# A two-layer decoder on one core: four hardware loops over groups and steps, written out

### What does this kernel compute?

```python
def reference(x, ctx, mask, ...):
    x = x + L0_attn(layernorm(x))        # 16 heads of 8; hyperbolic distance scores, causal, spike mask
    x = x + L0_xattn(layernorm(x), ctx)  # attention to ctx and to itself, an LSTM over the 64 steps, an MLP of 512
    x = x + L0_ffn(layernorm(x))         # 8 experts of 256, the best one per token, exact gelu
    x = x + L1_attn(layernorm(x))        # fast weights: 16 heads of 64, one inner gradient step per 64 tokens
    x = x + L1_xattn(layernorm(x), ctx)  # self and cross attention, an MLP of 512, three layernorms
    x = x + L1_ffn(layernorm(x))         # 8 experts of 256, the best two per token
    return x
```

### What was edited?

Four `nc.Fori` loops become Python loops, so that each trip's instructions are built once for each trip, with its addresses as constants. The bodies, their waits, the barriers and the order on each engine are the same.

```diff
-        with nc.Fori(0, GROUPS - 2) as g:
+        for g in range(GROUPS - 2):
             first_stage(S, g + 2, g + 1, g)
...
-            with nc.Fori(1, SEQ // LSTM_UNROLL - 1) as i:
+            for i in range(1, SEQ // LSTM_UNROLL - 1):
                 lstm_steps(S, i * LSTM_UNROLL, False, False)
...
-        with nc.Fori(0, GROUPS - 1) as g:
+        for g in range(GROUPS - 1):
             middle_stage(S, g, g + 1)
         middle_stage(S, GROUPS - 1, None)
...
-        with nc.Fori(0, GROUPS - 2) as g:
+        for g in range(GROUPS - 2):
             second_stage(S, g + 2, g + 1, g)
```

### What does the profiler show before the change?

How to read it: one execution, slowest core, us unless ns; L and a number is a source line. 1 busy time by engine, 2 the same in 40 slices (tenths; PEclk the granted TensorE clock), 3 DMA queues, 4 the chain that set the end, 5 groups by cost and what they waited for, 6 DMA issues and landing times. The chain is left out here.

```text
span 2763.6 us, 39791 instructions
## 1 busy us (share of the span) xinstructions
PE 2099.4 (76%) x15161; PEld 1297.9 (47%) x15161; DVE 1638.0 (59%) x3401; ACT 1116.2 (40%) x1915; POOL 675.8 (24%) x424
## 2 busy tenths in 40 slices
PE   2587877778789858687777778686868747878887
PEld 1465655655568734434344444444443424444443
DVE  3688778787435454646363645545464547766763
ACT  2476666677444423232323323232223223344432
POOL 1466554566200011203030302122120300000000
PEclk9777788876799969888888988898988868988999
DMA  2000000000050000000000000000000000000000
GB/s 65 5 4 6 6 6 4 5 3 7 1 140 1 1 1 1 2 0 1 1 1 1 1 1 1 1 0 1 0 0 0 1 8 4 8 15 8 8 4 8
DMA packets 40468, 22.77 MB, mean 8 GB/s; under 512 B 17648, under 2 KB 36896, under 8 KB 40352
## 3 DMA queue, kind: packets, MB, share of 16 engines
q1 hardware_dynamic: 40352, 21.10, 2.9%
HBM read 18.99 MB, written 2.10 MB: 8 GB/s over the span
## 5 line engine op out<-in xcount | busy, mean ns | idle before, releaser
L2292 POOL TENSOR_TENSOR arena<-arena,fw_g 128x1024 f32<-128x1024 f32 x32 | 75.4, 2356 | 655.1 <-DVE arena L2268 655.1
L1876 DVE TENSOR_TENSOR arena<-arena,lower_banks 128x512 f32<-128x512 f32 x96 | 66.1, 688 | 145.1 <-ACT arena L1864 140.7
L2444 DVE TENSOR_TENSOR arena<-arena,lower_banks 128x512 f32<-128x512 f32 x128 | 86.8, 683 | 96.1 <-ACT arena L2435 96.1
L2112 PE MATMUL upper_banks<-arena,fw_A 64*64 64x64 f32 x2048 | 86.8, 256 | 73.8 <-DVE arena L2259 73.8
L426 ACT ACTIVATE arena<-upper_banks 128x512 f32<-128x512 f32 x192 | 107.5, 593 | 84.1 <-PE upper_banks L397 53.3
L2435 ACT ACTIVATE arena<-lower_banks,moe_b 128x512 f32<-128x512 f32 x128 | 87.9, 687 | 122.6 <-PE lower_banks L2425 120.8
L539 POOL TENSOR_TENSOR score_mha<-score_mha,row_max_mha 128x1024 f32<-128x1024 f32 x64 | 121.5, 1904 | 55.8 <-DVE row_max_mha L477 55.8
L397 PE MATMUL upper_banks<-ident,score_mha 128*128 128x128 f32 x512 | 107.5, 356 | 29.5 <-ACT score_mha L523 15.0
L2425 PE MATMUL lower_banks<-c_xT,moe_w 128*128 128x512 f32 x256 | 129.4, 620 | 0.0
L2112 PEld LDWEIGHTS upper_banks<-arena,fw_A 64*64 64x64 f32 x2048 | 82.1, 168 | 95.2 <-issue 95.2
L2451 PE MATMUL upper_banks<-arena,moe_w 128*128 128x512 f32 x256 | 123.9, 598 | 3.7 <-DVE arena L2444 3.7
(11 more groups left out here) (447 smaller groups left out, 5441.5 us busy)
## 6 DMA issues: line engine op xcount, KB each, us to landing
ctx_cur<-in_ctx_dram SPq DMA_DIRECT2D x16, 256.0 KB, 2.9
moe_w<-in_L_ffn_W_dram SPq DMA_DIRECT2D x2, 1024.0 KB
out_dram<-arena SPq DMA_DIRECT2D x8, 256.0 KB, 2.3
arena<-in_mask_Bx1x1xS_ff_dram SPq DMA_DIRECT2D x16, 64.0 KB, 2.7
arena<-in_L_xattn_lstm_w_dram SPq DMA_DIRECT2D x1, 512.0 KB, 4.6
hid_w<-in_L_xattn_ffn_w_dram SPq DMA_DIRECT2D x2, 256.0 KB, 3.0
hid_w<-in_L_xattn_w_dram SPq DMA_DIRECT2D x2, 256.0 KB
fw_q<-in_L_attn_wq_dram SPq DMA_DIRECT2D x1, 512.0 KB
```

What stands on the lines that cost most here:

```text
L2112: mm = nc.tensor.matmul(pair[3][rows, h * TD:(h + 1) * TD], SA[rows, h, :], grad[rows, h * TD:(h + 1) * TD], start=False, stop=(b == 1 and ...
L2444: nc.vector.tensor_tensor(hid, hid, bank(ROW_BANK), ALU.mult).then_inc(S["moe1_scaled"], 1)
```

### What were the times without the change?

| | us |
|---|---|
| median of 3 runs | 2762.8 (2760.71 to 2765.63) |
| the profiled execution | 2765.26 |
| its span, first to last instruction | 2763.6 |
| first loop, 6 trips | 504.8 |
| LSTM loop, 2 trips | 93.6 |
| third loop, 7 trips | 1046.4 |
| fourth loop, 6 trips | 360.7 |

### What was expected?

No engine is full; chains between engines bound the kernel. Gains of 17.4 - 0.15 + 0.3 + 3.1 + 1.9 + 0.5 = 23.0 us, and 2.5 from profile to median, took 2765.26 to 2740 us, range 2734 to 2753.

### Did it help?

Run time went down by 0.89%.

The changed kernel takes 2739.75 us, the median of 4 runs (2737.96 to 2741.31), beside 2764.22 for the kernel before (4 runs, 2760.71 to 2768.31): a ratio of 0.9911, 95% interval 0.9894 to 0.9928, so 20 to 29 us faster. Its profiled execution took 2741.31 us, its span is 2739.6, which is 24.0 less than the span before. The forecast of 2740 us was met, in part by luck: two of its terms were too small, one had the wrong sign, some 3 us were lost where nothing was charged, and these nearly cancelled.

A forecast was written before the change was run, and what follows sets the result against it.

The forecast's parts named there:

- The stalled jumps of the third loop: Third loop: written-out trips take 147.0 us each, gaining 17.4 us on five trips and losing 0.15 on the seventh.
- The plain ends of the first loop: First loop: trips start 0.4 to 0.6 us later than they could; removing its loop ends gains 3.1 us.
- The fourth loop: Fourth loop: ScalarE's table load comes 0.36 us after the release; removing the loop ends gains 1.9 us, between 0 and 2.4.
- The code that must now be fetched: Written-out trips: 125 instruction packets, covered by the block before; nothing charged, at most 5.5 us lost.
- rival 2: Written-out code: PE runs out of instructions and waits for a whole packet each time, slower at 2822 us; chance 0.04.
- The LSTM: Second loop: one jump back, an entry and an exit removed gain 0.5 us, bounds -1.3 and +1.5.
- PE's code for this body is refetched trip after trip: Third loop on PE: jumps back stall about 3.4 us, and later trips fetch about 9 packets each.
- Rival 1: Third loop: PE's stall at a trip's start stays or is given back later; only 5.8 us gained, 2757 us; chance 0.05.
- rival 3: Loop-end shifts are eaten by later waits, third-loop trips cost 147.4 us: 2750 us; chance 0.05.

The follow-up runs named there:

- the last experiment: Changed kernel with each fourth-part stage loading the next stage's ctx into one of two buffers, but the third loop kept a loop: 2713.74 us, ratio 0.9849 to before.
- the first experiment: Only the third loop written out, the three others left as loops, against the kernel before: 2745.05 us, ratio 0.9954.

### Why was the prediction right, step by step?

- **The stalled jumps of the third loop**, 17.55 us with the exit: 20.1. The mechanism held, PE's wait and the trip shrank alike. The mis-sized term is the 147.0 us for a trip: those written out took 146.6 (1026.24 / 7). The first trip of before, from which I took it, was long in that profile (147.10); in the two later ones it took 145.80 and 145.88. How large the gain looks hangs on the five stalls of that profile: with three, as in a later one, some 9 us less were there to remove (890.3 against 899.3 us without the first trip). That the comparison met many was luck.
- **The plain ends of the first loop**, 3.1 us: 3.2. The shift of the first work was as read, and it reached the ends of the stages, in the sum of the six trips at least: 504.4 to 504.8 us in the four profiles of before and of the third loop alone, 500.8 to 501.6 in the four kernels with this loop written out. A single trip scatters by more than its 0.5 us.
- **The fourth loop**, 1.9 us: -0.6, with the wrong sign. The ends seem to have given their part, since the kernel with all but the third loop was 1.3 to 2.3 us shorter there than the profiles of before; 3.8 us went to the ctx loads.
- **The code that must now be fetched**, no charge, bounds to 5.5 us lost: this step failed, and by another way than was weighed. PE never ran out of code (rival 2: no wait of that kind appeared), and 121 packets instead of 88 cost nothing that shows in the third loop and the first: the third took 1026.24 us with six or seven packets in each trip, and 1025.9 to 1028.9 as an unstalled loop with none in trips two to seven. But the load that starts a stage landed later where such a packet fell beside it, and PE's waits for it in the eight stages with ctx came to 6.3 us more (36.7 against 30.4). I had looked for cover in the work of the block before and not at what else was in transfer.
- **The LSTM**, 0.5 us, bounds -1.3 and 1.5: 2.4, outside of them. The upper bound was too narrow by its own rows: 1.3 for the clock (47.45 - 46.19) and 0.5 make 1.8. The second trip's clock was 1.00 instead of 0.96, which the text left open. In the last experiment a written-out trip at 0.96 took 46.61 us and one at 1.00 45.58, each 0.6 to 0.8 under the loop's at the same clock, so the edit itself gives some 1.4 us in two trips instead of the 0.5, and the clock about 1.
- **"PE's code for this body is refetched trip after trip"**: true of that profile, but as a cause too simple. It is refetched when one packet too many falls into a trip, which hangs on where the loop's code lies. Rival 1 falls with PE's wait of 4.8 us in place of 8.6 and with the first experiment, rival 3 with the terms.

The Trainium skill's rule ("Runtime: NRT & Kernel Launch", section "Instruction fetch mechanics"), that a taken branch to a target outside of a window of two pages waits for a fetch, was weighed and set aside. The runs bear that out: trips of 1612 and of 1620 instructions of PE jumped back in 0.21 us and fetched nothing, and both kinds stalled at another place.

The same section of the Trainium skill gives PE a store of 2048 instructions, filled first in, first out in blocks of 256. The traces agree with the 256: 121 packets for the 30,322 matmuls and weight loads and some 800 more records of PE, about 257 to a packet. With eight such blocks, one of them fetched ahead, an estimate from that figure is that a trip with six packets keeps its code and one with a seventh loses its first block, as the counts above have it. How many blocks there are no run here counted.

What stays open: how much faster the changed kernel is depends on how often the kernel before happens to stall. In the first comparison that is 24.5 us; in the later ones, where before had medians of 2756.2 and 2755.9, the changed kernel itself was not run.

### What carries over to other kernels?

A compare-and-branch of microseconds on PE's line of a loop, with packets of instructions in every trip, was here a matter of where the loop's code lies: try moving it by some 100 instructions, before or beside writing it out, and keep in mind that an edit ahead of a long loop can switch such a stall on or off. Writing a loop out takes the jump away, and lets the next trip's data be loaded a trip ahead with constant addresses, which here gave as much again (in the traces 20.2 us in the fourth loop and 4.3 in the calls ahead of it). Look at loads at the start of a stage first, since that is where packets of instructions cost something here.

### What did the hardware show that was not expected?

- The same loop, with the same instructions, took 1036 to 1046 us, or 1028 by being moved 128 instructions; a jump took 0.21 us or 3.4.
- Six packets in a loop's first trip went with short jumps, seven with stalled ones, in both loops and in every kernel that kept them.
- One program stalled three, five and six times in three executions.
- With one packet of 16 KB beside it, a load of 256 KB landed 4.8 us after its issue, where 2.5 to 3.0 were usual.
- 128 waits on PE, all satisfied, took 13.8 us, 108 ns from one to the next, though each is shown with 51.
